# Two transformer layers with cross attention: turned context kept in DRAM for the second layer, and the maxima's DMA issued ahead of a beat's other GpSimd work

**Profiler page.** One profiled execution on the slowest core, in us unless ns is written; L12 is line 12 of the kernel. 1 busy time (PEld: TensorE's weight loads), 2 busy tenths in 40 slices (PEclk: granted clock), 3 DMA queues, 4 the chain that ended last, 5 costly groups with the idle time before them and its releaser, 6 DMA issues.

```text
span 3359.3 us, 43794 instructions
## 1 busy us (share of the span) xinstructions
PE 3061.1 (91%) x16000; PEld 1418.0 (42%) x16000; DVE 2045.8 (61%) x2732; ACT 1897.1 (56%) x3646; POOL 729.0 (22%) x972
## 2 busy tenths in 40 slices
PE   4887888989899999999999999999999999998998
PEld 1342333334345443544345343454434543443445
DVE  5555556667656676657666676566666665566621
ACT  1543546656574566646674565745666466646641
POOL 2332222312312233022320323121230013002010
PEclk8997989999999999999999999999999999999999
DMA  6443434534433435424343434333343214322212
GB/s 160 130 111 86 120 87 122 154 90 108 120 104 97 128 80 153 112 86 125 96 128 82 129 102 125 105 91 106 77 134 101 73 41 138 91 47 50 74 38 79
DMA packets 208597, 342.27 MB, mean 102 GB/s; under 512 B 25464, under 2 KB 107776, under 8 KB 207104
## 3 DMA queue, kind: packets, MB, share of 16 engines
q1 hardware_dynamic: 203264, 338.09, 36.3%
q0 software_dynamic: 5120, 1.39, 0.3%
HBM read 202.29 MB, written 114.75 MB: 94 GB/s over the span
## 4 chain that ended last, share of the span: by engine, by line
PE 67%; DVE 12%; DMA 6%; ACT 6%; POOL 4%; issue 3%; SPq 2%; DVEq 0%; ACTq 0%; POOLq 0%
PE pr L1303 15%; PE po L1320 14%; DVE mx L1111 8%; PE pd L1287 7%; PE pf L1170 5%; PE pf L1223 5%; PE pf L1236 4%; PE pf L1193 4%; PE pf L1211 3%; ACT ET L1020 3%; PE pf L1202 3%; DVE DEN L1119 3%; DMA QS<-MT 2%; PE pf L1228 2%; DMA WS<-parts 1%
## 5 line engine op out<-in xcount | busy, mean ns | idle before, releaser
L1020 ACT ACTIVATE ET<-pr 128x512 f32<-128x512 f32 (+1 forms) x2720 | 1478.4, 597 | 1268.4 <-PE pr L1303 1256.4
L1111 DVE TENSOR_REDUCE mx<-pd 128x2 f32<-128x800 f32 (+2 forms) x1600 | 1592.6, 1030 | 914.3 <-PE pd L1287 911.8
L1303 PE MATMUL pr<-QS,KS 64*128 64x512 f32 (+1 forms) x2720 | 857.2, 502 | 100.8 <-DMA QS<-MT 55.5
L1320 PE MATMUL po<-ET,V 128*32 128x512 f32 (+2 forms) x5440 | 748.8, 624 | 0.7 <-ACT OU L1026 0.7
L1303 PEld LDWEIGHTS pr<-QS,KS 64*128 64x128 f32 (+1 forms) x2720 | 342.5, 184 | 939.5 <-ACT ET L1020 654.0
L1287 PE MATMUL pd<-KS,QS 64*128 64x400 f32 (+2 forms) x3200 | 612.4, 372 | 107.1 <-DVE mx L1111 88.8
L1287 PEld LDWEIGHTS pd<-KS,QS 64*128 64x128 f32 x3200 | 370.9, 191 | 188.9 <-DVE mx L1111 141.0
L896 POOL TENSOR_TENSOR HS<-uT,HS 128x512 fp32r<-128x512 f32 (+4 forms) x168 | 190.0, 1131 | 607.6 <-ACT uT L984 607.6
L913 POOL DMA_DIRECT2D QS<-MT x160 | 93.8, 588 | 953.6 <-DVE MT L1135 950.7
L1223 PE MATMUL pf<-HS,WS 128*128 128x512 f32 x665 | 191.2, 417 | 11.5 <-issue 8.9
L1320 PEld LDWEIGHTS po<-ET,V 128*32 128x32 f32 (+2 forms) x5440 | 106.9, 108 | 203.5 <-issue 197.6
(11 more groups left out here) (81 smaller groups left out, 2060.0 us busy)
## 6 DMA issues: line engine op xcount, KB each, us to landing
WS<-parts SPq DMA_DIRECT2D x160, 320.0 KB, 3.0
QS<-scr_q SPq DMA_DIRECT2D x80, 512.0 KB, 5.6
scr_k<-HS SPq DMA_DIRECT2D x144, 200.0 KB
scr_q<-HS SPq DMA_DIRECT2D x96, 256.0 KB
KS<-scr_k SPq DMA_DIRECT2D x80, 300.8 KB, 5.2
KS<-scr_k SPq DMA_DIRECT2D x80, 300.0 KB, 6.1
KS<-scr_k SPq DMA_DIRECT2D x80, 192.0 KB, 4.8
scr_k<-HS SPq DMA_DIRECT2D x48, 256.0 KB
```

Of the source, the lines that this page charges most:

```text
L1020: activation(ET[0:q.rows[k], s % 2, 2 * pair + e, :], pr[e][0:q.rows[k], :], ACT.Exp).then_inc(score_free, 1)
L1111: v.reduce_max(mx[q.kind][:, t, 2 * p:2 * p + 2, c], pd[no % 2][:, :, 0:cols], AX_X).then_inc(unit_free, 1)
L1303: mm(pr[e][0:m, :], keys, queries, start=True, stop=True).then_inc(score_ready, 1)
L1320: ins = mm(po[32 * h:32 * h + own.shape[1], :], own, ET[0:m, s % 2, h, :], start=k == 0, stop=k == q.kt - 1)
```

**Old kernel.**

| | before |
|---|---|
| median of the runs | 3364.1 us |
| the profiled execution's own time | 3361.17 us |
| its span in the profile | 3359.3 us |
| TensorE busy | 3061.1 us, 91% |
| VectorE busy | 2045.8 us, 61% |
| ScalarE busy | 1897.1 us, 56% |
| GpSimd busy | 729.0 us, 22% |
| DMA | 342.27 MB, mean 102 GB/s |
| mean granted TensorE clock | 0.961 of full speed |

**Task.**

```python
def attn(x, ctx, wq, wk, wv, wo, bo):            # 20 heads of 16
    sim = einsum("bhid,bhjd->bhij", q, k) * 16 ** -0.5
    a = softmax(sim, axis=-1)
    return einsum("bhij,bhjd->bhid", a, v) @ wo + bo

h1 = layernorm(x, n1_g, n1_b)
x = attn(h1, h1, q1, k1, v1, o1_w, o1_b) + x      # 512 keys
h2 = layernorm(x, n2_g, n2_b)
x = attn(h2, context, q2, k2, v2, o2_w, o2_b) + x # 1601 keys
h3 = layernorm(x, n3_g, n3_b)
a, g = split(h3 @ ff_w1 + ff_b1, 2)
x = a * gelu(g) @ ff_w2 + ff_b2 + x
```

**Patch.** The first layer's passes store their turned context cT to DRAM after the last tc fill. Passes 4 to 7, of the second layer, have no tc fills and no load of CT: when the last v2b fill of the pass before has been computed, SyncE loads cT from DRAM, and the first k2 fill waits for it. In these phases the first four k2 fills are mixed with the normalisation n3 in place of the tc fills, and the rest of the fills is dealt over the same beats. On GpSimd `put_maxima` of a beat comes ahead of `beside` of the same beat and no longer behind it.

```diff
--- before.py
+++ after.py
@@ -112,13 +112,17 @@
             seq += [("q1", 2, 1), ("k1", 2, 1)] + places("k2", 0, 2 * len(CHUNKS))
             seq += [("q1", 2, 2), ("k1", 2, 2)]
         seq += (places("o2", c - 1) if c else []) + places("o1", c + 1)
-        cross = places("tc", c + 1)
+        cross = places("tc", c + 1) if c + 1 < B else []
         if i is not None:
             seq += mixed(places("v2b", c), places("n2", c + 1))
         else:
-            seq, cross = seq + mixed(cross, places("n2", c + 1)), []
-        seq += places("t2", c + 1) + mixed(cross + places("q2", c + 1), places("n3", c - 1) if c else [])
-        seq += places("k2", c + 1)
+
+            half = len(VALUE_FILLS["v2b"]) // 2
+            seq = seq[:half] + seq[half + half + 1:] + mixed(seq[half:half + half + 1], places("n2", c + 1))
+        beside_n3 = len(CHUNKS) if not cross else 0
+        seq += places("t2", c + 1) + mixed(cross + places("q2", c + 1) + places("k2", c + 1, 0, beside_n3),
+                                           places("n3", c - 1) if c else [])
+        seq += places("k2", c + 1, beside_n3)
         if c == 0:
             seq = mixed(seq, places("w", 0))
         if 0 < c <= len(W_PARTS):
@@ -290,7 +294,7 @@
 PLACES[BEATS + BEATS_BEHIND] = list(BEHIND)
 
 ORDER = [p for beat in sorted(PLACES) for p in PLACES[beat]]
-assert len(set(ORDER)) == len(ORDER) == N * (sum(STAGE.values()) + 3 * TT + 1) + L * NO_FILL["w"]
+assert len(set(ORDER)) == len(ORDER) == N * (sum(STAGE.values()) + 3 * TT + 1) + L * NO_FILL["w"] - (N - B) * STAGE["tc"]
 BEAT_OF = {p: beat for beat in PLACES for p in PLACES[beat]}
 
 FILL, LN0, SPLIT, FILLS_BEFORE, SPLITS_BEFORE, STORED = {}, {}, {}, {}, {}, []
@@ -562,6 +566,9 @@
         scr = {(k, i): nc.dram_tensor(f"scr_{k}_{i}", (H, ROWS if k[0] == "q" else DATA, JP if k == "k2" else T), F32,
                                       kind="Internal").ap() for k in ("q1", "k1", "q2", "k2") for i in range(2)}
 
+
+        turned = [nc.dram_tensor(f"turned_{b}", (CC, 2, JP), F32, kind="Internal").ap() for b in range(B)]
+
         parts = [[nc.dram_tensor(f"parts_{l}_{c}", (P, 5, P), F32, kind="Internal").ap() for c in range(2 * FM)]
                  for l in range(L)]
 
@@ -590,6 +597,8 @@
         small_in = sem("small_in")
         w_in = {k: sem("w_in_" + k) for k in USES}
         ctx_in_sem = sem("ctx_loaded")
+        turned_out = sem("turned_out")
+        turned_in = sem("turned_in")
         raw_in = sem("raw_in")
         raw_high = sem("raw_high")
         parts_in = [sem(f"parts_in{i}") for i in range(2)]
@@ -741,11 +750,19 @@
                     for which, what, l in LOAD_BEHIND.get((stage, i, f), []):
                         sp.wait_ge(fill_ready, FILL[stage, i, f] + 1)
                         load_weights(which, what, l)
-                if stage == "tc" and f == STAGE[stage] - 1 and i < 2:
+                if stage == "tc" and f == STAGE[stage] - 1:
+                    if i < 2:
+                        sp.wait_ge(fill_ready, filled(stage, i))
+                        load_context(i + 1)
+                    sp.wait_ge(fill_free, filled(stage, i))
+                    sp.dma_start(turned[i], cT[:, :, :]).then_inc(turned_out, 16)
+                if stage == "v2b" and f == STAGE[stage] - 1 and B <= i + 1 < N:
+
                     sp.wait_ge(fill_ready, filled(stage, i))
-                    load_context(i + 1)
+                    sp.wait_ge(turned_out, 16 * B)
+                    sp.dma_start(cT[:, :, :], turned[i + 1 - B]).then_inc(turned_in, 16)
                 if stage == "ff2":
-                    if f == TT - 1 and i + 3 < N:
+                    if f == TT - 1 and i + 3 < B:
                         sp.wait_ge(fill_ready, filled(stage, i))
                         load_context(i + 3)
                     if i // B == L - 1:
@@ -921,12 +938,12 @@
                     gp.tensor_tensor(own, own, DEN[q.kind][rows, part * P:(part + 1) * P], ALU.mult).then_inc(divided[q.kind], 1)
 
             for beat in range(FIRST_BEAT, BEATS + BEATS_BEHIND + 1):
+                for q in PUT_AT.get(beat, []):
+                    put_maxima(q)
                 for p in PLACES.get(beat, []):
                     beside(*p)
                 if beat == FIRST_BEAT:
                     put_maxima(GROUPS[0])
-                for q in PUT_AT.get(beat, []):
-                    put_maxima(q)
                 if ended_slot(beat, DIVIDE, DIVIDE_ALONE):
                     divide(ended_slot(beat, DIVIDE, DIVIDE_ALONE))
 
@@ -1001,6 +1018,8 @@
                         ins = copy(to[:, :, h0:h1, 0:DH], from_.rearrange("p (k h d) -> p k h d", k=n, d=DH))
                     ins.then_inc(done, 1)
                 elif stage == "tc":
+                    if f == 0 and i:
+                        act.wait_ge(turned_out, 16 * i)
                     c, (k0, k1) = f // len(TC_CHUNKS), TC_CHUNKS[f % len(TC_CHUNKS)]
                     n0, cols = k0 * P, min(J, k1 * P) - k0 * P
                     if k1 == JT:
@@ -1187,6 +1206,8 @@
 
             def cross_keys(pf, i, f):
                 pe.wait_ge(w_in["kv2"], LOADED["kv2", "k2", i])
+                if f == 0 and i >= B:
+                    pe.wait_ge(turned_in, 16 * (i - B + 1))
                 c, n0, cols = KEY_JOBS[f]
                 r, m = DC[c]
                 for k in range(2):
```

**After the run.** New time over old: 0.990, so faster.

The kernel after the change took 3341.97 us against 3368.51 us before, medians of four runs each on one chip. One of the four runs after took 8134.24 us, at a granted clock of 1.0; nothing here explains it, and it is left out of the ratio. The median of the other three is 3337.69 us, 30.8 us less than before. The ratio is 0.990, with a 95% interval of 0.9865 to 0.9935: about 1% faster. The forecast was 3324 us and 3303 to 3347 us.

What follows compares the result with a forecast made beforehand. The prediction took TensorE to bound the kernel, busy for 91% of the span. From 3364 us it took 16 us for context and 26 us for order and added 2 us for ScalarE: 3324 us, range 3303 to 3347 us.

Steps and rivals of the forecast that it cites:

- TensorE bounds the kernel: Whole kernel: TensorE is busy for 91% of the span, and what it still waits for is small.
- The context part gives 16 us (17.6 us of transposes): Second layer: 104 transposes, 17.6 us, leave TensorE, and their copies leave ScalarE; 16 us gained, nearly all of the TensorE work.
- The order part gives 26 us, less 2 us for ScalarE: GpSimd's earlier maxima DMA ends half of TensorE's 55.5 us of waits, 26 us; later splits hold ScalarE, 2 us lost.
- The two are summed: Whole kernel: the gains of both parts add, 3364 - 16 - 26 + 2 = 3324 us.
- the very wait that the forecast took as its example: Around 2045 us: GpSimd issues finished maxima's DMA late, TensorE waits 2.94 us; issued before the beat's work, this wait would vanish.
- The new DMAs cost nothing: Context load is as large as the one replaced, well ahead of the first key fill; four 1.2 MB stores have room.
- The way to the slower side, GpSimd standing in front of unfinished maxima: GpSimd waits for VectorE's maxima before runnable work, about 1 us in each of 80 groups: about 3385 us; slower, chance 0.04.

Runs made afterwards that it cites:

- in the second: The whole change run once more without edits, beside its parts on one chip, against the kernel before: median 3337.04 us, ratio 0.9896.

**Why the prediction was right, and which of its sizes were off.**

The main cause of the measured gain: TensorE has about 16 us less work, from the turning of context that the second layer no longer does, and it waits less for late maxima; and the second keeps the first from being lost. The context part alone (turned context kept in DRAM) changed nothing (ratio 1.0005, 0.9991 to 1.0020), the order alone (the maxima's DMA put first on GpSimd) gave 13.9 us, both together 35.5 us of mean span. Both together thus gain some 22 us more than the two alone, and by the estimate from span times granted clock some 20 us of that are TensorE's clock: with the context part alone the mean granted clock was 0.9517 against 0.9567 before, with both parts 0.9593.

- **TensorE bounds the kernel.** Right. It is busy for 92% of the span after the change, and in span times granted clock the two parts nearly add: 16.0 us for the context alone, 7.2 us for the order alone, 25.4 us for both.
- **The context part gives 16 us (17.6 us of transposes).** The size was right as work at full clock, 16.0 us with an uncertainty of some 4 us. It was wrong as time: alone it gave nothing. The step that failed is that removed work is worth its own duration whatever else it moves. With the fills dealt anew, the maxima of two groups in the phase of pass 6's cross attention came late on GpSimd, behind splits that waited for ScalarE. TensorE then waited 3.55 us for one of them and ran the next 13.2 us at a granted clock of 0.51, busy for 13.13 us of them. This phase took 299.1 us, against 288.4 us before; with the maxima put first in the last two phases alone it took 284.3 us, and the kernel's mean span fell by 17.2 us, from 3371.5 us on one chip to 3354.3 us on another, with span times clock the same to 1 us. With the maxima put first everywhere but there the phase took 298.9 us again. The Trainium skill says in "TensorE: Matmul & The Clock Gate", Part 1, that waits for a DMA between bursts of matmuls bring the throttle back, so that each burst starts cold ("HAM oscillation — how this bites in real kernels"). By that rule the short wait costs more than itself, and this trace agrees: half of 13.2 us at half clock is about 6.6 us behind a wait of 3.55 us. The rule does not give the price, though: the kernel before waited 3.24 us for late maxima in the same phase, and its clock was low for only 3.3 us behind it. So it is shown that putting the maxima first there gives the 17.2 us back, but not why the low clock lasted so long without it.
- **The order part gives 26 us, less 2 us for ScalarE.** The mechanism was right: the delay of finished maxima behind GpSimd's other work of the same beat went. Half of 55.5 us is 27.8 us, so the 26 us is a little less than the half that it was called. TensorE's waits for the maxima fell from 55.5 us to 17.5 us with the order alone, more than the half that was counted. The size was off. Alone the part gave 13.9 us, since an ended wait is partly followed by another: TensorE's waits for ScalarE rose by 4.6 us at the exponentials and by 13.4 us at the key fills' copies, together 18.0 of the 38.0 us. The 2 us taken off for this was too little. These waits are of one execution of each kernel, and the remaining 20 us are more than the average run gained.
- **The two are summed.** This failed too, the other way. On top of the context part the order was worth 36.5 us of mean span (3371.5 to 3335.0 us), because it takes away the waits that the context part had made, and the low clock behind them; 17.2 us of it came from the last two phases. The total of 40 us was forecast from terms of 16 and 24 us; alone they measured 0 and 13.9 us, and together 30.8 us by medians in the first comparison, without the run of 8134.24 us, and 34 us (3371.05 to 3337.04 us) in the second. The range up to 3347 us held both. That the total came out near the forecast owes something to luck: both terms were too large by themselves, and their interaction, which the forecast did not have, made up for most of it.
- **The clock.** No term of the forecast has it, though it decided what the context part was worth, and though it also fell behind the very wait that the forecast took as its example, of 2.94 us in the kernel before: it was 0.50 over the 6 us from 2052 us on, with TensorE busy throughout.
- **The new DMAs cost nothing.** Not contradicted: without the four stores and four loads the ratio was 0.9898, with them 0.9896, and the mean spans differ by 1.2 us with an uncertainty of some 6 us.
- **The way to the slower side, GpSimd standing in front of unfinished maxima.** It did not show. GpSimd's wait for VectorE in front of this DMA was 950.7 us before and 976.3 us after, 0.3 us more for each of 80 groups, and the part made the kernel faster. Its price did not add up either: 1 us in each of 80 groups, all of it passed on, is 80 us, which on top of the forecast is 3404 us and not 3385 us. What the order alone does with the filled ring of splits was not separated from the rest.
- **What stays open.** The profiled span fell by only 15 us because its clock was 0.956; of the runs after, one at 0.960 took 3329.04 us. Which stalls set this scatter was not tried; in the profile after, most of the low clock lies in the first 1750 us (mean clock 0.94). Nor was it tried to remove the 8 late groups that the whole change still has, two of them by 9.5 us.

**What to carry to other kernels.**

Where TensorE is near its bound, judge a change by span times granted clock beside the span: the product falls when work or waits leave TensorE, and the clock tells whether a stall took the gain back. Take both as means over many runs, since the product of one kernel also scatters (3210 to 3228 us over the 12 runs with the order alone). When a static schedule is dealt anew, look in the new trace for small items that others wait for (here a row of maxima) and that stand behind larger work on an in-order engine, and put them first. Parts of a change that meet in one wait must be timed together and apart, since their single gains do not add.

**What the runs showed of the hardware.**

After a wait of 3.55 us the granted clock fell to 0.51 for 13.2 us, although TensorE was busy for 13.13 us of that time; after a wait of 3.28 us in the same phase it was 0.50 for 10.00 us in which TensorE was busy throughout. In the kernel before it was 0.50 for only 3.3 us behind a wait of 3.24 us, with TensorE as busy. I had not expected the low clock to last for so long under full load, and no run here shows what decides between the two. Over the runs of one unchanged kernel the time goes with the clock: with the order alone, runs at 0.964 and 0.965 took 3345.94 and 3346.95 us, and one at 0.954 took 3370.78 us.
